# Flamingo layer on one core: own semaphores and double tiles for the query and key parts, normalising and centring on other engines, new stage orders

## The chip, the core and the metric

One NeuronCore of a Trainium2 chip runs the whole program. Its engines are TensorE (PE, with weight loads shown as PEld), VectorE (DVE), ScalarE (ACT), GpSimd (POOL) and SyncE (SP, whose queue issues all DMAs here). Each engine has an instruction stream of its own; streams meet only at semaphores. The metric is the device time of one execution in microseconds (us).

## The reference

The layer is a gated cross-attention followed by a gated ternary FFN, on 128 sequences of 64 tokens of width 128, in float32:

```
q = layernorm(x) @ w_q.T + b_q;  k, v = ctx @ w_k.T + b_k, ctx @ w_v.T + b_v      # 16 heads of 8
scores = einsum('bhqd,bhkd->bhqk', q, k) / sqrt(8); masked where mask == 0
x = x + tanh(g_xattn) * (softmax(scores) @ v) @ w_o.T + b_o under the same gate
h = gelu(bitlinear(layernorm(x), w1, b1));  x = x + tanh(g_ffn) * bitlinear(h, w2, b2)
bitlinear(x, w, b): rmsnorm, tokens rounded to 8 bits by their own maximum, weights to -1, 0, 1
```

## The kernel before, in words

The 128 sequences are cut into 16 chunks c of 8 sequences (512 tokens, four tiles of 128 x 128). A chunk passes some thirty stages, and every engine has a table, `step`, that lists its stages in the order in which it runs them, each with a chunk: `now` = i, `nxt` = i + 1, `new` = i + 2, `later` = i + 3, `far` = i + 4, `mid` = i - 1, `old` = i - 2. `pace` walks i over the chunks. So each engine's order is written out by hand, and the overlap of chunks follows from the five tables and the semaphore waits (`after`, `after_slot`). The steady stretch is one such step per chunk, about 34 us long.

A chunk's way through the stages that matter here:

- LayerNorm of x: `moments` (DVE), `root_norm` (POOL), `normalise` (POOL, L712, four tiles); then on PE `x_transposes` (L495), `project_q` (L508), `ctx_transposes` (L503), `project_k` (L512), `project_v` (L519), with ACT copying out of PSUM (`x_out`, `q_out`, `ctx_out`, `v_out`) and DVE writing k (`k_out`, L985).
- Three-way bfloat16 parts of q and k: `q_parts`, `k_parts` on POOL, four instructions each.
- The spread: SP sends the parts to the tiles `q_s` and `k_s`, where the six products of parts lie below one another as rows of the contraction: `spread_q` (L322, 6 DMAs of 128 KB), `spread_k` (L330, 12 DMAs of 64 KB). All of a chunk's spread DMAs count on one semaphore, `spread_in`, and the parts have one tile each, so the next chunk's parts wait until the whole spread has landed.
- Row maxima: `scores_max` (PE, L437, eight pieces per chunk into two PSUM tiles), `maxima` (DVE, L898, eight reductions), `max_parts` (DVE), `max_transposes` (PE, L545), `max_out` (ACT, L637). SP then sends the maxima as six more rows of `q_s` (`maxima`, L336).
- Scores proper: `scores` (PE, L454, eight pieces), `exponentials` (ACT, L605), `values` (PE, L468, four pieces), `attended` (DVE), `att_transposes`, `project_out` (PE), `residual` (DVE).
- The FFN, one and two steps later: `token_moments`, `centre` (DVE, L943), `token_top`, `token_scale` (DVE), `token_integers` (POOL, L755), `in_transposes`, `hidden` (PE), `gelu`, `squares` (ACT), `hidden_top` (DVE), `hidden_integers` (POOL, L749), `hidden_T` (PE, L479, then ACT, L656), `down` (PE, L486), `result` (DVE, L1017), `store` (SP, L341).

On SP the spread of k for chunk c + 1 stands right behind the maxima of chunk c. The weights are made ternary by `ternary_weights` at step -2, on DVE and PE.

## Time and profile before

| | |
|---|---|
| time, median of 3 runs (lowest, highest) | 650.66 us (647.85, 655.5) |
| profiled execution: its time, its span | 651.02 us, 649.2 us |
| mean granted TensorE clock in it | 0.738 of full speed |
| busy share of the span: PE, PEld, DVE, ACT, POOL | 73%, 52%, 53%, 47%, 48% |
| hardware DMA queue: share of 16 engines' span | 40.5% |

The busy shares are averages over a start, fourteen steady steps and a drain, so none of them says what one step waits for. That is read from the chain of waits and from the timeline of one step. TensorE's clock has two levels, 1.2 and 2.4 GHz; the granted clock of a stretch is the share of the upper one, so 0.5 is 1.2 GHz throughout.

### The profile page before, as it was taken

Reading aid. Unit: us, or ns where it says so; the run is one execution under the profiler, and the core shown is the slowest. Engines: PE = TensorE matmul, PEld = TensorE weight load, DVE = VectorE, ACT = ScalarE, POOL = GpSimd, SP = SyncE. Lnnn points to the kernel's source line nnn. Section 1 sums busy time; section 2 is a strip of 40 time slices with the busy share of each in tenths; the row PEclk is TensorE's granted clock in tenths of the full one; section 3 lists DMA queues with packets and bytes.
Section 4 is the critical chain, followed back from the end, with each engine's and each line's share of the span. In section 5 each row is a group of like instructions: output and inputs, shape, how many; then the busy total and the mean of one; then the engine's idle time right before and its main releaser. Section 6 shows DMA issues by size and latency. Waiting matters only on the chain.

```text
span 649.2 us, 17137 instructions
## 1 busy us (share of the span) xinstructions
PE 472.5 (73%) x6832; PEld 340.3 (52%) x6832; DVE 343.8 (53%) x1083; ACT 303.9 (47%) x559; POOL 313.5 (48%) x412
## 2 busy tenths in 40 slices
PE   0445595959688787869696969696978886779552
PEld 0223473747475656565565657564747564637221
DVE  7263152646557474736474746574655545554331
ACT  0111313463728282836465554656382827263541
POOL 2464260837364646455464647372736444304132
PEclk9999957686958586867778686868685957565555
DMA  3365745444553536354544544455454243100000
GB/s 92 93 102 82 112 71 74 73 78 86 65 81 64 84 72 87 70 72 76 63 86 78 85 78 85 79 86 77 70 65 79 49 59 57 14 19 3 17 16 16
DMA packets 60489, 44.05 MB, mean 68 GB/s; under 512 B 5899, under 2 KB 60155, under 8 KB 60411
## 3 DMA queue, kind: packets, MB, share of 16 engines
q1 hardware_dynamic: 60411, 42.97, 40.5%
q8 instruction: 54, 0.88, 0.6%
q14 instruction: 24, 0.20, 0.1%
HBM read 12.49 MB, written 4.26 MB: 26 GB/s over the span
## 4 chain that ended last, share of the span: by engine, by line
PE 43%; SPq 20%; DMA 16%; issue 8%; DVE 6%; POOL 4%; ACT 2%; DVEq 0%; POOLq 0%; ACTq 0%
SPq L330 17%; DMA k_s<-k_p 15%; PE o_ps L468 12%; PE s_ps L437 9%; PE b_ps L512 4%; PE y_ps L486 4%; PE y_ps L479 3%; PE t_ps L454 2%; SPq L336 2%; PE t_ps L528 2%; DVE k_s L788 2%; DVE row_max L898 1%; ACT maxT L637 1%; PE t_ps L538 1%; DVE max_p L906 1%
## 5 line engine op out<-in xcount | busy, mean ns | idle before, releaser
L898 DVE TENSOR_REDUCE row_max<-s_ps 128x8 f32<-128x512 f32 x128 | 86.2, 689 | 110.2 <-PE s_ps L437 109.3
L605 ACT ACTIVATE probs<-t_ps 128x512 f32<-128x512 f32 x128 | 74.0, 596 | 129.1 <-PE t_ps L454 127.5
L437 PE MATMUL s_ps<-k_s,q_s 99*64 99x128 bf16 x1024 | 66.3, 279 | 67.7 <-DMA k_s<-k_p 66.2
L468 PE MATMUL o_ps<-v_s,probs 128*64 128x18 f32 x2048 | 108.7, 259 | 0.0
L468 PEld LDWEIGHTS o_ps<-v_s,probs 128*64 128x64 f32 x2048 | 104.0, 206 | 5.7 <-issue 5.7
L437 PEld LDWEIGHTS s_ps<-k_s,q_s 99*64 99x64 bf16 x1024 | 44.2, 142 | 93.3 <-DMA k_s<-k_p 68.9
L656 ACT ACTIVATE hqT<-y_ps 128x512 bf16<-128x512 int16 x64 | 38.1, 596 | 76.9 <-PE y_ps L479 76.9
L454 PE MATMUL t_ps<-q_s,k_s 105*64 105x64 bf16 x2048 | 57.9, 218 | 16.6 <-ACT probs L605 9.5
L1017 DVE SCALAR_TENSOR_TENSOR y_t<-y_ps,hs,x_b 128x128 f32<-128x128 f32 x64 | 22.3, 349 | 89.2 <-PE y_ps L486 89.2
L706 POOL TENSOR_TENSOR hs<-hs,minus_half 128x4 f32<-128x4 f32 x16 | 16.2, 1015 | 105.0 <-DVE hs L996 105.0
L454 PEld LDWEIGHTS t_ps<-q_s,k_s 105*64 105x64 bf16 x2048 | 50.1, 132 | 26.1 <-ACT probs L605 11.4
L749 POOL TENSOR_SCALAR hq_f<-hid,hs 128x512 f32<-128x512 f32 x64 | 44.1, 694 | 24.9 <-DVE hs L1009 17.9
L712 POOL TENSOR_SCALAR xn<-x_t,mv,rstd 128x128 f32<-128x128 f32 x64 | 51.3, 812 | 0.1
L719 POOL TENSOR_SCALAR q_p<-q_f 128x512 bf16<-128x512 f32 x16 | 9.9, 621 | 80.9 <-DMA k_s<-k_p 80.9
L479 PE MATMUL y_ps<-ident_b,hq_f 128*128 128x128 bf16 x256 | 33.9, 274 | 17.5 <-POOL hq_f L749 12.3
L991 DVE TENSOR_REDUCE hs<-hid 128x1 f32<-128x512 f32 x64 | 40.8, 677 | 4.5 <-ACT hid L671 4.5
L486 PE MATMUL y_ps<-w2qT,hqT 128*128 128x128 bf16 x256 | 36.6, 292 | 6.9 <-ACT hqT L656 6.9
L650 ACT ACTIVATE square<-hid 128x512 f32<-128x512 f32 x64 | 40.2, 628 | 1.8
L486 PEld LDWEIGHTS y_ps<-w2qT,hqT 128*128 128x128 bf16 x256 | 22.7, 128 | 25.8 <-ACT hqT L656 15.7
L755 POOL TENSOR_SCALAR xq_f<-centred,ln 128x128 f32<-128x128 f32 x64 | 23.2, 379 | 21.9 <-DVE ln L964 21.9
L512 PE MATMUL b_ps<-ctxT,wkT 128*128 128x512 f32 x32 | 32.5, 1120 | 0.0
L508 PE MATMUL a_ps<-xnT,wqT 128*128 128x512 f32 x32 | 23.9, 836 | 10.9 <-ACT xnT L611 10.9
(136 smaller groups left out, 856.1 us busy)
## 6 DMA issues: line engine op xcount, KB each, us to landing
q_s<-q_p SPq DMA_DIRECT2D x96, 128.0 KB
k_s<-k_p SPq DMA_DIRECT2D x192, 64.0 KB
x_t<-in_x SPq DMA_DIRECT2D x16, 256.0 KB, 3.0
ctx_t<-in_ctx SPq DMA_DIRECT2D x16, 256.0 KB, 5.8
out<-y_t SPq DMA_DIRECT2D x16, 256.0 KB, 2.4
keep<-mask_rows_d SPq DMA_DIRECT2D x16, 128.0 KB, 5.3
k_s<-mask_rows_d SPq DMA_DIRECT2D x16, 48.0 KB
q_s<-maxT SPq DMA_DIRECT2D x16, 48.0 KB
```

The costliest lines, as they stand in the source:

```text
L330: sp.dma_start(k_s[c % SPREADS][row:row + DK, i, :, :], k_p[i * S:(i + 1) * S, part, :]).then_inc(done, 16)
L437: last = nc.tensor.matmul(s_ps[f][b * S:(b + 1) * S, n, :, :], q_s[c % SPREADS][0:MAX_ROW, hp, at], k_s[c % SPREADS][0:MAX_ROW, :, hp, at] ...
L454: last = nc.tensor.matmul(t_ps[u % 2][i * S:(i + 1) * S, hp, :], k_s[c % SPREADS][0:ROWS, i, hp, at], q_s[c % SPREADS][0:ROWS, hp, at], st ...
L468: last = nc.tensor.matmul(o_ps[b * S:(b + 1) * S, at:at + VW], probs[j % 2][:, b, hp, :], v_s[c % 2][:, 2 * j + b, hp, :], start=True, sto ...
L479: last = nc.tensor.transpose(qT_ps[:, n * P:(n + 1) * P], low[:, n * P:(n + 1) * P], ident_b[:, :])
L486: last = nc.tensor.matmul(y_out, hqT[j % 2][:, n, :], w2qT[:, n, :], start=(n == 0), stop=(n == HID // P - 1))
L512: nc.tensor.matmul(b_ps[:, :], wkT[:, :], ctxT[:, :], start=True, stop=True).then_inc(k_done, 1)
L605: nc.scalar.activation(probs[(u // 2) % 2][:, u % 2, :, :], t_ps[u % 2][:, :, :], ACT.Exp)\
L712: nc.gpsimd.tensor_scalar(xn[:, j, :], x_t[c % X_SLOTS][:, j, :], mv1[c % 2][:, j, 0:1], rstd1[:, j:j + 1], ALU.subtract, ALU.mult).then_i ...
L749: nc.gpsimd.tensor_scalar(hq_f[j % 2][:, :], hid[:, j, :], hs[:, 5, j:j + 1], ROUND + LOW, ALU.mult, ALU.add).then_inc(hq_ready, 1)
L898: nc.vector.tensor_reduce(row_max[:, j, :, heads].rearrange("p i n -> p n i"), s_ps[f][:, :, :, :], AX.X, ALU.max).then_inc(s_maxed, 1)
L991: nc.vector.tensor_reduce(hs[:, 0, j:j + 1], hid[:, j, :], AX.X, ALU.max, apply_absolute_value=True).then_inc(hs_step, 1)
```

## The change

- Query and key parts: the semaphore `spread_in` becomes `q_in` (6 DMAs) and `k_in` (13 with the mask rows); `q_p` and `k_p` become two tiles each. The parts of chunk c now wait for the spread of chunk c - 2. The working tile `rest` is still one, so `q_parts` and `k_parts` wait for each other.
- `x1` (attended tokens) gets two tiles, `v_s` three, `x_t` eight. Weights and biases of the setup lie in tiles that the loop uses later; `xqT` and `scale_pT` become one tile, copied at once.
- `normalise` moves from POOL to DVE, `centre` from DVE to POOL.
- Every `step` table is new, with chunks as numbers relative to i. `ternary_weights` runs just ahead of the first `scores_max` and `maxima`; the constant rows are sent behind the first load of ctx.

```diff
-SPREAD_DMAS = 3 * len(TERMS) + 1
+Q_DMAS = len(TERMS)
+K_DMAS = 2 * len(TERMS) + 1
 SPREADS = 3
-X_SLOTS = 6
+X_SLOTS = 8
+V_SLOTS = 3
...
-        q_p = sb("q_p", [P, 3, TOK], BF16)
-        k_p = sb("k_p", [P, 3, TOK], BF16)
+        q_p = [sb(f"q_p{i}", [P, 3, TOK], BF16) for i in range(2)]
+        k_p = [sb(f"k_p{i}", [P, 3, TOK], BF16) for i in range(2)]
...
-        v_s = [sb(f"v_s{i}", [P, BATCHES, HP, VW]) for i in range(2)]
+        v_s = [sb(f"v_s{i}", [P, BATCHES, HP, VW]) for i in range(V_SLOTS)]
...
-        x1 = sb("x1", [P, PAIRS, P])
+        x1 = [sb(f"x1{i}", [P, PAIRS, P]) for i in range(2)]
...
-        spread_in = [sem(f"spread_in{i}") for i in range(SPREADS)]
+        q_in = [sem(f"q_in{i}") for i in range(SPREADS)]
+        k_in = [sem(f"k_in{i}") for i in range(SPREADS)]
...
-        def pace(step, setup=None):
-            for i in range(-4, CH + 3):
+        def pace(step):
+            for i in range(-9, CH + 3):
                 step(i)
-                if setup and i in setup:
-                    setup[i]()
...
                 if c == 0:
+                    constant_rows()
...
             def spread_q(c):
-                done = spread_in[c % SPREADS]
+                if c == 0:
+                    out_bias_rows()
+                    bias_rows()
+                done = q_in[c % SPREADS]
...
-                order = ((store, older), (load_x, far), (maxima, now), (spread_k, nxt), (load_ctx, later),
-                         (mask_rows, later), (spread_q, new))
-                for stage, c in order:
+                order = ((load_x, 9), (spread_q, 7), (store, 2), (maxima, 6), (spread_k, 7), (load_ctx, 9),
+                         (mask_rows, 9))
...
-                    after_slot(pe, spread_in, c, 16 * SPREAD_DMAS)
+                    if c == 0:
+                        ternary_weights()
+                    after_slot(pe, q_in, c, 16 * Q_DMAS)
+                    after_slot(pe, k_in, c, 16 * K_DMAS)
...
+                order = ((hidden, -2, 0), (scores_max, 0, 3, 0), (scores_max, 0, 3, 1), (hidden, -2, 1),
+                         (project_out, -1), (max_transposes, 0), (hidden, -2, 2), (hidden, -2, 3), (x_transposes, 2),
...
-                nc.scalar.copy(xqT[:, :], qT_ps)
-                nc.scalar.copy(scale_pT[:, :], scaleT_ps).then_inc(xqT_ready, 1)
+                nc.scalar.copy(xqT[:, :], in_ps).then_inc(xqT_ready, 1)
...
+                order = ((gelu, -2, 1), (squares, -2, 0), (max_out, 0), (gelu, -2, 2), (gelu, -2, 3),
+                         (squares, -2, 1), (x_out, 2), (squares, -2, 2), (ctx_out, 2), (squares, -2, 3), (q_out, 2),
...
-            def normalise(c):
-                after(pool, ln1_rstd, c, 1, 1)
-                after(pool, x_T, c, 1, 0)
-                for j in range(PAIRS):
-                    nc.gpsimd.tensor_scalar(xn[:, j, :], x_t[c % X_SLOTS][:, j, :], mv1[c % 2][:, j, 0:1],
-                                            rstd1[:, j:j + 1], ALU.subtract, ALU.mult).then_inc(xn_ready, 1)
-            def parts_of(src, part, ready, c, sent, done):
-                after(pool, ready, c, 1, 1)
-                after_slot(pool, spread_in, c - 1, 16 * SPREAD_DMAS)
+            def parts_of(src, part, c, sent, done):
...
             def q_parts(c):
-                parts_of(q_f[:, :], q_p, q_ready, c, 0, q_split)
+                after(pool, q_ready, c, 1, 1)
+                after(pool, k_split, c, 1, 0)
+                after_slot(pool, q_in, c - 2, 16 * Q_DMAS)
+                parts_of(q_f[:, :], q_p[c % 2], c, 0, q_split)
             def k_parts(c):
-                parts_of(k_f[:, :], k_p, k_ready, c, 3, k_split)
+                after(pool, k_ready, c, 1, 1)
+                after(pool, q_split, c, 1, 1)
+                after_slot(pool, k_in, c - 2, 16 * K_DMAS)
+                parts_of(k_f[:, :], k_p[c % 2], c, 3, k_split)
...
+            def centre(c):
+                after(pool, ln2_step, c, LN2_STEPS, 2 * PAIRS)
+                after(pool, xq_f_ready, c, PAIRS, 0)
+                for j in range(PAIRS):
+                    nc.gpsimd.tensor_scalar(centred[:, j, :], x1[c % 2][:, j, :], mv2[:, j, 0:1], 0.0,
+                                            ALU.subtract, ALU.add).then_inc(centred_ready, 1)
...
+                order = ((k_parts, 4), (centre, 2), (root_hidden, 1), (base_out, 1), (hidden_integers, 1, 0),
+                         (hidden_integers, 1, 1), (root_token, 2), (hidden_integers, 1, 2), (hidden_integers, 1, 3),
+                         (q_parts, 5), (token_integers, 2), (root_norm, 6))
...
+            def normalise(c):
+                after(dve, ln1_rstd, c, 1, 1)
+                after(dve, x_T, c, 1, 0)
+                for j in range(PAIRS):
+                    nc.vector.tensor_scalar(xn[:, j, :], x_t[c % X_SLOTS][:, j, :], mv1[:, j, 0:1],
+                                            rstd1[:, j:j + 1], ALU.subtract, ALU.mult).then_inc(xn_ready, 1)
+                if c == 0:
+                    bias_parts(slice(0, HID), 9)
...
-                after(dve, x1b2_ready, c, 1, 0)
+                after(dve, x1b2_ready, c - 1, 1, 0)
+                after(dve, centred_ready, c - 1, PAIRS, 0)
...
-            def centre(c):
+            def token_var(c):
                 after(dve, ln2_step, c, LN2_STEPS, 2 * PAIRS)
                 nc.vector.tensor_scalar(ln2[:, 0, :], mv2[:, :, 1], RMS_EPS * EPS / (1.0 + RMS_EPS), None, ALU.add)\
                   .then_inc(ln2_var, 1)
-                after(dve, xq_f_ready, c, PAIRS, 0)
-                for j in range(PAIRS):
-                    last = nc.vector.tensor_scalar(centred[:, j, :], x1[:, j, :], mv2[:, j, 0:1], None, ALU.subtract)
-                last.then_inc(centred_ready, 1)
...
+                order = ((maxima, 0, 2, 1), (maxima, 0, 3, 0), (maxima, 0, 3, 1), (max_parts, 0), (normalise, 2),
+                         (residual, -1), (token_moments, -1), (hidden_top, -2, 0), (hidden_top, -2, 1),
```

The tables tell little by themselves; three places of the streams follow. Names in the rows are tiles: `s_ps<-k_s,q_s` is `scores_max`, `t_ps<-q_s,k_s` is `scores`, `o_ps` is `values`, `y_ps<-ident_b,hq_f` is `hidden_T`, `y_ps<-w2qT,hqT` is `down`, `y_ps<-ident_b,xq` is `in_transposes`, `w1qT` and `b_rows` are `hidden`.

PE in a steady step, from the first piece of the next chunk's `scores_max` on, before:

```order
L437 MATMUL s_ps<-k_s,q_s 64x128 x8
L468 MATMUL o_ps<-v_s,probs 64x18 x16
L486 MATMUL y_ps<-w2qT,hqT 128x128 x4
L437 MATMUL s_ps<-k_s,q_s 64x128 x16
L454 MATMUL t_ps<-q_s,k_s 64x64 x32
L479 MATMUL y_ps<-ident_b,hq_f 128x128 x4
L468 MATMUL o_ps<-v_s,probs 64x18 x16
L486 MATMUL y_ps<-w2qT,hqT 128x128 x4
L468 MATMUL o_ps<-v_s,probs 64x18 x16
L479 MATMUL y_ps<-ident_b,hq_f 128x128 x4
L512 MATMUL b_ps<-ctxT,wkT 128x512
L486 MATMUL y_ps<-w2qT,hqT 128x128 x4
```

PE at the same place now:

```order
L449 MATMUL s_ps<-k_s,q_s 64x128 x8
L491 MATMUL y_ps<-ident_b,hq_f 128x128 x4
L480 MATMUL o_ps<-v_s,probs 64x18 x16
L498 MATMUL y_ps<-w2qT,hqT 128x128 x4
L449 MATMUL s_ps<-k_s,q_s 64x128 x16
L491 MATMUL y_ps<-ident_b,hq_f 128x128 x4
L449 MATMUL s_ps<-k_s,q_s 64x128 x8
L498 MATMUL y_ps<-w2qT,hqT 128x128 x4
L449 MATMUL s_ps<-k_s,q_s 64x128 x8
L568 MATMUL y_ps<-ident_b,xq 128x128 x4
L569 MATMUL y_ps<-ident_b,scale_p 128x128
L449 MATMUL s_ps<-k_s,q_s 64x128 x8
```

Two pieces of `scores`, two of the three `values` and `project_k` no longer stand behind the first piece of `scores_max`; they stand ahead of it.

PE from the transposes of the maxima on, before and then now:

```order
L545 MATMUL s_ps<-ident_b,max_p 48x128 x4
L571 MATMUL a_ps<-w1qT,xqT 128x512
L573 MATMUL a_ps<-b_rows,scale_pT 128x512
L495 MATMUL a_ps<-ident,xn 128x128 x4
L508 MATMUL a_ps<-xnT,wqT 128x512
L503 MATMUL b_ps<-ident,ctx_t 128x128 x4
L454 MATMUL t_ps<-q_s,k_s 64x64 x32
L519 MATMUL a_ps<-wvT,ctxT 64x64 x16
L454 MATMUL t_ps<-q_s,k_s 64x64 x16
```

```order
L557 MATMUL s_ps<-ident_b,max_p 48x128 x4
L583 MATMUL b_ps<-w1qT,xqT 128x512
L585 MATMUL b_ps<-b_rows,xqT 128x512
L583 MATMUL a_ps<-w1qT,xqT 128x512
L585 MATMUL a_ps<-b_rows,xqT 128x512
L507 MATMUL a_ps<-ident,xn 128x128 x4
L515 MATMUL b_ps<-ident,ctx_t 128x128 x4
L520 MATMUL a_ps<-xnT,wqT 128x512
L524 MATMUL b_ps<-ctxT,wkT 128x512
L466 MATMUL t_ps<-q_s,k_s 64x64 x32
```

Two pieces of `hidden` instead of one, and `project_k`, now stand between the transposes of the maxima and the first `scores`.

SP in a steady step, before and then now:

```order
L299 DMA x_t<-in_x 128x4x128
L336 DMA q_s<-maxT 6x8x512
L330 DMA k_s<-k_p 8x8x512 x12
L303 DMA ctx_t<-in_ctx 128x4x128
L309 DMA keep<-mask_rows_d 128x512
L312 DMA k_s<-mask_rows_d 3x16x512
L322 DMA q_s<-q_p 16x8x512 x6
L341 DMA out<-y_t 128x4x128
```

```order
L304 DMA x_t<-in_x 128x4x128
L331 DMA q_s<-q_p 16x8x512 x6
L350 DMA out<-y_t 128x4x128
L345 DMA q_s<-maxT 6x8x512
L339 DMA k_s<-k_p 8x8x512 x12
L308 DMA ctx_t<-in_ctx 128x4x128
L315 DMA keep<-mask_rows_d 128x512
L318 DMA k_s<-mask_rows_d 3x16x512
```

The load of x moved ahead of the spread of q; the maxima are still followed at once by the next chunk's spread of k.

## Rows read from the trace of the kernel before

**Rows 1.** The page's chain that ended last, shares of the span by line.

```profile
SPq L330 17%; DMA k_s<-k_p 15%; PE o_ps L468 12%; PE s_ps L437 9%; PE b_ps L512 4%; PE y_ps L486 4%; PE y_ps L479 3%; PE t_ps L454 2%; SPq L336 2%; PE t_ps L528 2%; DVE k_s L788 2%; DVE row_max L898 1%; ACT maxT L637 1%; PE t_ps L538 1%; DVE max_p L906 1%
```

**Rows 2.** Timeline of PE: start us, us, line, operation, count, idle before and releaser.

```profile
80.88 0.64 PE L437 MATMUL s_ps<-k_s,q_s 99*64 99x128 bf16 x8 [4.67 <-DMA k_s<-k_p]
...
319.37 0.64 PE L437 MATMUL s_ps<-k_s,q_s 99*64 99x128 bf16 x8 [5.25 <-DMA k_s<-k_p]
...
338.27 0.40 PE L545 MATMUL s_ps<-ident_b,max_p 128*48 128x128 bf16 x4 [0.30 <-DVE max_p L913]
...
352.69 0.41 PE L437 MATMUL s_ps<-k_s,q_s 99*64 99x128 bf16 x8 [3.40 <-DMA k_s<-k_p]
...
556.13 0.64 PE L437 MATMUL s_ps<-k_s,q_s 99*64 99x128 bf16 x8 [2.72 <-DMA k_s<-k_p]
...
577.50 0.62 PE L545 MATMUL s_ps<-ident_b,max_p 128*48 128x128 bf16 x4
```

**Rows 3.** Timeline of SP's queue over one step.

```profile
304.31 0.78 SPq L336 DMA_DIRECT2D q_s<-maxT  x1
305.13 7.81 SPq L330 DMA_DIRECT2D k_s<-k_p  x12
...
324.38 4.17 SPq L322 DMA_DIRECT2D q_s<-q_p  x6
...
339.31 0.78 SPq L336 DMA_DIRECT2D q_s<-maxT  x1
```

**Rows 4.** Windows, one steady step: us, busy of PE, PEld, DVE, ACT, POOL, granted clock.

```profile
332.00:365.00 33.00, 26.69 (x431) 19.50 (x428) 20.47 (x65) 19.00 (x35) 19.30 (x25) 0.81 0.49 81
```

**Rows 5.** Windows, short stretches of steady steps, same columns.

```profile
200.40:202.10 1.70, 0.63 (x4) 0.42 (x4) 1.70 (x6) 1.50 (x4) 0.00 (x0) 1.00 0.10 29
...
203.80:205.50 1.70, 1.70 (x38) 1.37 (x39) 1.06 (x4) 1.49 (x3) 1.01 (x1) 0.50 0.58 78
```

**Rows 6.** Timeline of PE: one `values` piece at either clock level.

```profile
346.86 1.09 PE L468 MATMUL o_ps<-v_s,probs 128*64 128x18 f32 x32
...
357.37 1.90 PE L468 MATMUL o_ps<-v_s,probs 128*64 128x18 f32 x32
```

**Rows 7.** Timeline of ACT: the first `hidden_T` copy after the maxima's transposes at 338.27.

```profile
346.92 0.59 ACT L656 ACTIVATE hqT<-y_ps 128x512 bf16<-128x512 int16 x1
```

**Rows 8.** Groups of instructions by line: count, busy us, mean ns of one, idle before.

```profile
L898 DVE TENSOR_REDUCE row_max<-s_ps 128x8 f32<-128x512 f32 x128 | 86.2, 689 | 110.2 <-PE s_ps L437 109.3
...
L1017 DVE SCALAR_TENSOR_TENSOR y_t<-y_ps,hs,x_b 128x128 f32<-128x128 f32 x64 | 22.3, 349 | 89.2 <-PE y_ps L486 89.2
...
L888 DVE TENSOR_TENSOR att<-o_ps,inv_sum 128x256 f32<-128x256 f32 x32 | 13.6, 424 | 1.1
...
L884 DVE RECIPROCAL inv_sum<-o_ps 128x32 f32<-128x32 f32 x32 | 11.5, 358 | 23.8 <-PE o_ps L468 23.8
```

**Rows 9.** Timeline of DVE: first and last of the 10 instructions of `token_scale`, then `max_parts`.

```profile
323.46 0.51 DVE L956 TENSOR_TENSOR ln<-ln 128x4 f32<-128x4 f32 x1
...
325.51 0.30 DVE L978 TENSOR_TENSOR scale_p<-inv_scale,scale_p 128x4 bf16<-128x4 f32 x1
...
370.24 0.20 DVE L906 TENSOR_SCALAR max_p<-row_max 128x64 bf16<-128x64 f32 x1
...
370.96 0.23 DVE L913 TENSOR_TENSOR max_p<-max_rest,max_p 128x64 bf16<-128x64 f32 x1
```

**Rows 10.** Tile xn: its writer, duration ns min/median/max, first and last start, forms.

```profile
L712 POOL TENSOR_SCALAR xn<-x_t,mv,rstd x64: 782/796/1335, 19.4 to 499.9; 128x128 f32<-128x128 f32 x64
```

**Rows 11.** Groups by line, as in Rows 8: one POOL group, one DVE group.

```profile
L755 POOL TENSOR_SCALAR xq_f<-centred,ln 128x128 f32<-128x128 f32 x64 | 23.2, 379 | 21.9 <-DVE ln L964 21.9
...
L943 DVE TENSOR_SCALAR centred<-x,mv 128x128 f32<-128x128 f32 x64 | 13.9, 280 | 0.0
```

**Rows 12.** Timeline of SP's queue in the start.

```profile
22.26 2.83 SPq L370 DMA_DIRECT2D mask_rows_d<-mask_p  x4
...
42.53 7.87 SPq L330 DMA_DIRECT2D k_s<-k_p  x12
```

More of the change, by code:

```diff
@@ L123, in flamingo_kernel @@
         stats1 = sb("stats1", [P, PAIRS, 6])
-        mv1 = [sb(f"mv1{i}", [P, PAIRS, 2]) for i in range(2)]
+        mv1 = sb("mv1", [P, PAIRS, 2])
         var1 = sb("var1", [P, PAIRS])
@@ L387, in step @@
             def step(i):
-                older, old, mid, now, nxt, new, later, far = (i + n for n in range(-3, 5))
-                order = ((store, older), (load_x, far), (maxima, now), (spread_k, nxt), (load_ctx, later),
-                         (mask_rows, later), (spread_q, new))
-                for stage, c in order:
+                order = ((load_x, 9), (spread_q, 7), (store, 2), (maxima, 6), (spread_k, 7), (load_ctx, 9),
+                         (mask_rows, 9))
+                for stage, ahead in order:
+                    c = i + ahead
                     if 0 <= c < CH and not (stage == load_x and c == 0):
                         stage(c)
-            pace(step, {-4: constant_rows, -3: out_bias_rows, -2: bias_rows})
+            pace(step)
             for i in range(2):
@@ L589, in step @@
+                for stage, ahead, *part in order:
+                    c = i + ahead
                     if 0 <= c < CH:
                         stage(c, *part)
-            pace(step, {-2: ternary_weights})
+            pace(step)
         @block.scalar
@@ L770, in step @@
             def step(i):
-                older, old, mid, now, nxt, new, later, far = (i + n for n in range(-3, 5))
-                order = ((q_parts, new), (hidden_integers, old, 3), (token_integers, mid), (base_out, mid),
-                         (normalise, later), (k_parts, new), (root_norm, far), (root_hidden, mid),
-                         (hidden_integers, mid, 0), (hidden_integers, mid, 1), (hidden_integers, mid, 2),
-                         (root_token, now))
-                for stage, c, *part in order:
+                order = ((k_parts, 4), (centre, 2), (root_hidden, 1), (base_out, 1), (hidden_integers, 1, 0),
+                         (hidden_integers, 1, 1), (root_token, 2), (hidden_integers, 1, 2), (hidden_integers, 1, 3),
+                         (q_parts, 5), (token_integers, 2), (root_norm, 6))
+                for stage, ahead, *part in order:
+                    c = i + ahead
                     if 0 <= c < CH:
```

121 lines of the change are left out of this document (58 added, 63 removed).

## The prediction

> **What bounds the kernel now.** I read the chain of waits first. It ends on no engine: 17% of it is SP issuing the spread of k (L330) and 15% that spread in flight [rows 1]. So a steady step is a loop through SP and the DMA engines, and its length is what counts. The timeline of PE gives it. The first piece of `scores_max`, which waits for the spread, starts at 80.88 for chunk 1 and at 556.13 for chunk 15 [rows 2]: 14 steps of 33.95 us. Ahead of them lie 80.9 us of start, behind them 21.4 us to the transposes of the last maxima (577.50) and 71.7 us of drain to the span's end at 649.2.
>
> The loop in one step: `scores_max` starts at 319.37, the transposes of the maxima at 338.27, 18.9 us later; the next `scores_max` at 352.69, 14.4 us after that [rows 2]. The second part is the loop's fixed piece: SP sends the maxima 1.04 us after the transposes (339.31), then takes 7.81 us to issue the spread of k [rows 3], and the data land some 5 to 6 us later. As a mean over the 14 steps it is 33.95 - 18.9 = 15.05 us. In the first part PE is not waiting for `scores_max` alone: its order puts `values`, `scores`, `down` and `project_k` between the eight pieces. In the fixed piece, on the other hand, PE runs out of work and stands still for 2.7 to 5.3 us [rows 2]. No engine is full: a step of 33 us holds 26.7 us of PE, 20.5 of DVE, 19.0 of ACT and 19.3 of POOL [rows 4], and PE's figure contains work at the lower clock.
>
> **The change, part by part.**
>
> *Stage orders on PE.* SP's order still has the spread of k for the next chunk behind the maxima of this one, so the fixed piece stays at 15.05 us. What shrinks is the first part. All eight `scores` and three of four `values` now run inside the fixed piece, and between the first `scores_max` and the transposes stand only the other `scores_max`, one `values`, two `hidden_T` and `down`, and short matmuls. That stretch is then set by DVE. From the first `result` on, DVE has in its order: four `result` of 0.35 (1.4), `k_out` (a 128x512 read of PSUM like `row_max`, 0.7), two `attended` of 0.42 + 0.36 (1.6), `row_max` 8 x 0.69 (5.5) [rows 8], `token_scale` from 323.46 to 325.81 (2.35) and `max_parts` from 370.24 to 371.19 (0.95) [rows 9]: 12.5 us.
>
> When does the first `result` come? It waits for `down`, which waits for the `hidden_T` copy on ACT. Now that copy ends 346.92 + 0.59 - 338.27 = 9.24 us after the transposes of the maxima [rows 2, 7]. The new ACT order puts one more `gelu` and one more exponential ahead of it, 128x512 each like the copy: 2 x 0.6 = 1.2. On PE the first `values` now stands ahead of `hidden_T`: 1.1 at the upper clock [rows 6], so the copy ends at 11.5. `down` stands behind the second `values`, which starts with the copy: 0.5 more; `down` itself is four 128-column matmuls like the transposes, 0.4 [rows 2]. First `result` at 12.4, end of the step at 12.4 + 12.5 = 24.9, with half a microsecond for the hops between engines **25.4 us**. The loop through the spread gives nearly the same: 15.05 + DVE's last 8 to 10 us behind the first `row_max` = 23 to 25. Both bind, so a later spread would show at once.
>
> *Clock.* The granted clock in the old step was 0.81 [rows 4]. Half-clock work costs: a `values` record takes 1.90 us against 1.09, factor 1.74 [rows 6]. The lower level set in after PE stood still, and there was a second kind of drop: with PE busy 0.63 of 1.70 us at 200.4 (waits on ACT around `x_transposes`), it ran at 0.50 from 203.8 on for two such slices [rows 5]. The new step has no wait of 3 us, but these small ones remain. I take one such drop per step: 3.4 us at half clock lose 3.4 x (1 - 1/1.74) = 1.4 us. Bounds: none lost, 25.4; all of the stretch of `scores`, `values`, `hidden_T` and `down` at half clock. That is some 15 us of PE at the upper level; less what hides under ACT and DVE I count four `values` (3.2) and twice as much for the rest, 6.4 at most: 31.8. I take **26.8 us** per step.
>
> *Normalise to DVE, centre to POOL.* DVE gains 4 x 0.28 and loses as much [rows 11]: nothing. POOL loses 4 x 0.80 = 3.2 [rows 10] and gains 4 centrings, bounded by 0.38 (one pointer scalar, as in L755) and 0.80 (L712) [rows 10, 11]: 1.5 to 3.2; I take 1.5, since the new instruction has L755's operands. POOL's 19.3 us become about 17.6 of 26.8. Its work is covered, with little slack in one place: `q_parts` and `token_integers` come behind `hidden_integers`, and `in_transposes`, in the middle of `scores_max` on PE, waits for the latter. By the same sums that slack is about 0.7 us.
> The longest normalising took 1.335 us against a median of 0.796 [rows 10], so something on the chip can lengthen a POOL instruction. The Trainium skill (GPSIMD Engine Reference, Key points) says that GpSimd shares its SBUF interfaces with VectorE and contends with instructions in a 2-port mode or with two SBUF inputs; by that, normalising on VectorE would slow GpSimd beside it. The rows can't tell what ran beside that longest one, but its size bounds such a loss, and it is in a rival below.
>
> *Own semaphores, two tile sets.* The parts no longer wait for the previous spread. In the old step that wait was POOL's, not the loop's: nothing gained in itself, but it lets `q_parts` run early. What is added: `k_parts` and `q_parts` wait for each other, 3.6 us of POOL each, covered; on SP the spread of q (4.17 us [rows 3]) now waits for `q_parts` just ahead of the maxima. By my sums the parts end 18 us into a step, the spread of q is issued by 22, the maxima are due at 26.4: covered by 4 us. Two `x1` tiles, three `v_s`, eight `x_t`, the single `in_out` copy: off the loop, nothing.
>
> *Start.* The constant rows end at 25.1 (22.26 + 2.83) as before, and SP starts the first spread of k at 42.53 [rows 12], 17.4 us later. Of these the spread of q is 4.2 [rows 3] and the rest loads and rows of masks and biases; with ctx loaded ahead of them I estimate 14.4 us, so a spread at 39.5: 3 us earlier. Chunk 1 then starts at 78. Bounds: no gain, or twice it.
>
> *Drain.* Same stages, same order, no next chunk to hide: 71.7 us stay; the piece before it is 10 us instead of 21.4.
>
> **Sum.** 78 + 14 x 26.8 + 10 + 71.7 = 534.9 us of span, and 1.8 us around it as in the profiled execution (651.02 against 649.2): **537 us**. That execution is 0.4 us above the median of the runs shown, which changes nothing.
>
> **Rivals.**
> 1. *The clock stays low through `scores` and `values`.* For: the `values` piece at 357.37 ran at the lower level though PE had worked since 352.69 [rows 2, 6]. Against: the one at 346.86, among the same stages, had the upper level [rows 6], ahead of the stop instead of behind it, and there the new order puts them. Step 31.8: 78 + 445.2 + 81.7 + 1.8 = 607 us.
> 2. *POOL is late.* Centring costs 0.80 instead of 0.38 (+1.7), and two POOL instructions a step take the 0.54 more that the longest normalising took (1.335 - 0.796 [rows 10], +1.1); less the slack of 0.7 that is +2.1 per step, 28.9, 566 us. For: that one long instruction; against: the median, at which nearly all ran. The port rule of the GPSIMD Engine Reference in the Trainium skill, cited above, speaks for it too.
> 3. *Nothing is gained:* the loop through SP is as long as before, because `scores_max` waits for some other stage of its new neighbours (`in_transposes`, `hidden`) as long as it did for `values`. Step about 34, 647 us. Against: these neighbours are short and their inputs are early by the sums.
> 4. *Slower: PE becomes the bound at the lower clock throughout.* A step's 26.7 us of PE at 0.81 is about 22 us at the upper level, 38 at the lower. If the denser order never wins the upper level, the step is 38: 78 + 532 + 81.7 + 1.8 = 694 us. It turns slower at (651 - 161.5) / 14 = 35 us a step, so most of every step would have to run at 1.2 GHz. Against: the dense matmuls (`hidden`, `project_out`, `scores_max`) ran at the upper level in every old step, even behind a stop of 5 us.
>
> **Chances.** Forecast 0.68, rivals 0.14, 0.10, 0.04 and 0.04. The likeliest case alone has 510 to 560 us (steps of 25 to 28.5). The range reaches to rival 2 and most of the way to 1: 508 to 590 us. About 1% is what a measurement here tells from no change; faster 0.93, within it 0.03, slower 0.04.
>
> **What would show it.** In the new profile: the first `scores_max` of successive chunks 25 to 28.5 us apart; from it to the transposes of the maxima about 10 us, from there to the next about 15 to 17; PE's waits on the spread of k gone or under 1.5 us; DVE busy about three quarters of a step, its waits on `scores_max` small; granted clock of steady steps above 0.85; chunk 1 starting near 78. Wrong it would be if the stops on the spread of k stay at 3 us or more (the fixed piece grew), if PE is at 0.5 in most of a step (rivals 1, 4), or if POOL's `token_integers` are what `in_transposes` waits for (rival 2).

## The result, and the profile after

| | before | changed |
|---|---|---|
| time, median (lowest, highest) | 653.08 us (647.85, 658.23) | 616.75 us (611.3, 625.32) |
| ratio to before, 95% interval | | 0.9395, 0.926 to 0.9529 |
| profiled execution: time, span | 651.02, 649.2 us | 620.99, 619.2 us |
| granted TensorE clock in it | 0.738 | 0.671 |
| busy share: PE, DVE, ACT, POOL | 73, 53, 47, 48% | 78, 60, 49, 50% |

The forecast was 537 us with a range of 508 to 590. The change is faster, but by a third of what was forecast, and the clock went down instead of up. Ratios here are taken between those runs of each kernel that lie within 1.5% of its fastest, so they need not be the quotient of the medians, and the profiled execution of the changed kernel is one of its slower ones.

The chain of waits of the changed kernel answers to [rows 1]. First its shares by engine, then by line:

```profile
PE 63%; issue 10%; DVE 9%; ACT 8%; SPq 5%; DMA 3%; POOL 1%; DVEq 0%; ACTq 0%; POOLq 0%
PE o_ps L480 12%; PE s_ps L449 8%; PE t_ps L466 5%; PE y_ps L498 5%; PE t_ps L550 5%; PE y_ps L491 4%; PE a_ps L520 4%; PE t_ps L540 3%; ACT hqT L667 3%; ACT probs L616 3%; PE b_ps L524 2%; PE b_ps L585 2%; PE a_ps L507 2%; PE a_ps L585 2%; PE b_ps L583 2%
```

The issue of the spread of k (17%) and its flight (15%) are gone from the chain. PE carries 63% of it, spread over nearly all of its lines: an engine that is late by a little in many places, not in one stage. What PE waited for, before and then now (us in total, times, longest):

```profile
PE s_ps L437 <- DMA k_s<-k_p: 66.2, 16, 7.1
```

```profile
PE s_ps L449 <- DMA k_s<-k_p: 6.5, 1, 6.5
```

So the stop that the change aimed at went away; the one wait that is left is that of the first chunk. Yet the step hardly shrank. The timeline of PE after, to be laid beside [rows 2] (start us, us, line, operation, count, idle before):

```profile
79.00 0.62 PE L449 MATMUL s_ps<-k_s,q_s 99*64 99x128 bf16 x8
...
313.28 0.62 PE L557 MATMUL s_ps<-ident_b,max_p 128*48 128x128 bf16 x4
...
333.16 0.62 PE L449 MATMUL s_ps<-k_s,q_s 99*64 99x128 bf16 x8
...
347.33 0.62 PE L557 MATMUL s_ps<-ident_b,max_p 128*48 128x128 bf16 x4
...
533.16 0.62 PE L449 MATMUL s_ps<-k_s,q_s 99*64 99x128 bf16 x8
...
545.73 0.40 PE L557 MATMUL s_ps<-ident_b,max_p 128*48 128x128 bf16 x4 [0.41 <-DVE max_p L935]
```

From chunk 1's `scores_max` (79.00) to chunk 15's (533.16) are 14 steps of 32.44 us, against 33.95 before and 26.8 in the forecast. From the transposes of the maxima to the next `scores_max` PE takes 19.9 us (forecast 15 to 17), from there to the transposes 14.2 (forecast 10), and it never stops for more than 1.1 us at a time on that way. The windows of that step say why (us, busy time of PE, PEld, DVE, ACT, POOL, granted clock, DMA):

```profile
313.28:347.33 34.05, 30.65 (x427) 21.28 (x426) 21.37 (x65) 19.16 (x34) 18.86 (x25) 0.65 0.53 78
313.28:320.50 7.22, 6.35 (x19) 3.13 (x19) 4.01 (x15) 4.86 (x11) 2.81 (x4) 0.50 0.29 52
320.50:331.00 10.50, 8.09 (x241) 6.42 (x240) 5.37 (x21) 6.60 (x11) 7.02 (x9) 0.99 0.64 84
331.00:347.33 16.33, 16.21 (x170) 11.73 (x169) 11.98 (x31) 7.70 (x13) 9.04 (x13) 0.50 0.56 85
```

Only 10.5 of 34 us run at 2.4 GHz. The level falls at 331 us behind short stops, which the forecast had charged with one short drop a step:

```profile
324.29 0.93 PE L466 MATMUL t_ps<-q_s,k_s 105*64 105x64 bf16 x32 [1.10 <-ACT probs L616]
...
328.74 0.38 PE L491 MATMUL y_ps<-ident_b,hq_f 128*128 128x128 bf16 x4 [0.26 <-DVE y_t L1037]
...
330.43 0.53 PE L466 MATMUL t_ps<-q_s,k_s 105*64 105x64 bf16 x21 [1.00 <-issue]
```

In the last of the windows PE is busy for 16.21 of 16.33 us and stays at 1.2 GHz all the same. With the factor of 1.74 between the levels [rows 6], those 23.55 us at the lower level cost 23.55 x (1 - 1/1.74) = 10.0 us. That is an estimate of what PE would save, not of the step: steps that keep the upper level throughout take 28 us in e1 and e10 below, fillers included. The old step of [rows 4], at 0.81, was one of the better ones. Over all steady steps, from the transposes of chunk 2 to those of chunk 15, before and then now:

```profile
129.75:577.50 447.75, 358.93 (x5495) 263.98 (x5495) 256.73 (x819) 244.41 (x450) 234.58 (x307) 0.74 0.44 71
```

```profile
115.69:545.73 430.04, 381.48 (x5496) 263.77 (x5495) 277.44 (x819) 244.43 (x436) 236.03 (x315) 0.67 0.51 74
```

The same 13 steps got 17.7 us shorter. PE stands still for 40.3 us less in them (48.6 instead of 88.8, span less busy time), but with the same matmuls it is busy 22.6 us longer. Of the 30 us that the span lost, 17.7 lie here, 12.0 in the first two steps (transposes of chunk 0 to chunk 2: 66.86 to 129.75 before, 64.84 to 115.69 now), 2.0 ahead of them, and the drain gave back 1.8. In these first two steps most of the FFN is still missing (381 matmuls in the first, 427 in a full step), and there the stop that went away shortens the step: the first took 30.12 us with PE busy for 24.47, and now takes 24.38 with 22.33, at a level as low as elsewhere (0.72 and 0.64).

### The profile page after: what moved, and what is told of

It is laid out like the page before. It is cut to its first block, busy times and chain, and to the rows that moved or that the text cites. A ratio compares the mean times of both kernels' runs of the same rounds, so it can differ in the third digit from the quotient of the medians.

```text
span 619.2 us, 17171 instructions
## 1 busy us (share of the span) xinstructions
PE 485.9 (78%) x6832; PEld 335.4 (54%) x6832; DVE 370.8 (60%) x1085; ACT 304.1 (49%) x543; POOL 306.9 (50%) x413
## 4 chain that ended last, share of the span: by engine, by line
PE 63%; issue 10%; DVE 9%; ACT 8%; SPq 5%; DMA 3%; POOL 1%; DVEq 0%; ACTq 0%; POOLq 0%
PE o_ps L480 12%; PE s_ps L449 8%; PE t_ps L466 5%; PE y_ps L498 5%; PE t_ps L550 5%; PE y_ps L491 4%; PE a_ps L520 4%; PE t_ps L540 3%; ACT hqT L667 3%; ACT probs L616 3%; PE b_ps L524 2%; PE b_ps L585 2%; PE a_ps L507 2%; PE a_ps L585 2%; PE b_ps L583 2%
## 5 line engine op out<-in xcount | busy, mean ns | idle before, releaser
L763 POOL TENSOR_SCALAR centred<-x,mv 128x128 f32<-128x128 f32 x64 | 44.9, 718 | 143.3 <-DVE mv L959 143.3
L480 PE MATMUL o_ps<-v_s,probs 128*64 128x18 f32 x2048 | 91.9, 236 | 5.5 <-issue 5.2
L480 PEld LDWEIGHTS o_ps<-v_s,probs 128*64 128x64 f32 x2048 | 85.6, 172 | 12.0 <-issue 9.2
L449 PE MATMUL s_ps<-k_s,q_s 99*64 99x128 bf16 x1024 | 72.2, 301 | 20.3 <-DVE row_max L920 10.3
L616 ACT ACTIVATE probs<-t_ps 128x512 f32<-128x512 f32 x128 | 71.1, 596 | 31.8 <-PE t_ps L466 30.0
L449 PEld LDWEIGHTS s_ps<-k_s,q_s 99*64 99x64 bf16 x1024 | 49.7, 156 | 40.1 <-issue 24.1
L491 PE MATMUL y_ps<-ident_b,hq_f 128*128 128x128 bf16 x256 | 33.2, 272 | 20.4 <-POOL hq_f L756 14.2
L507 PE MATMUL a_ps<-ident,xn 128*128 128x128 f32 x64 | 16.6, 411 | 24.7 <-DVE xn L895 14.2
L491 PEld LDWEIGHTS y_ps<-ident_b,hq_f 128*128 128x128 bf16 x256 | 19.2, 117 | 28.8 <-POOL hq_f L756 15.9
L550 PE MATMUL t_ps<-woT,attT 128*128 128x128 f32 x128 | 31.4, 422 | 0.0
L550 PEld LDWEIGHTS t_ps<-woT,attT 128*128 128x128 f32 x128 | 26.9, 311 | 6.6 <-issue 6.6
L520 PE MATMUL a_ps<-xnT,wqT 128*128 128x512 f32 x32 | 29.4, 1018 | 0.5 <-ACT xnT L622 0.5
```

Source lines behind the costliest of these rows:

```text
L449: last = nc.tensor.matmul(s_ps[f][b * S:(b + 1) * S, n, :, :], q_s[c % SPREADS][0:MAX_ROW, hp, at], k_s[c % SPREADS][0:MAX_ROW, :, hp, at] ...
L480: last = nc.tensor.matmul(o_ps[b * S:(b + 1) * S, at:at + VW], probs[j % 2][:, b, hp, :], v_s[c % V_SLOTS][:, 2 * j + b, hp, :], start=Tru ...
L491: last = nc.tensor.transpose(qT_ps[:, n * P:(n + 1) * P], low[:, n * P:(n + 1) * P], ident_b[:, :])
L520: nc.tensor.matmul(a_ps[:, :], wqT[:, :], xnT[:, :], start=True, stop=True).then_inc(q_done, 1)
L550: last = nc.tensor.matmul(wo_ps[:, j * P:(j + 1) * P], attT[:, j * P:(j + 1) * P], woT[:, :], start=False, stop=(j == PAIRS - 1))
L616: nc.scalar.activation(probs[(u // 2) % 2][:, u % 2, :, :], t_ps[u % 2][:, :, :], ACT.Exp)\
```

## The experiments

Each expectation names its own rivals by a letter. Theory C, throughout: the time is in the clock. PE's level falls in the stretch of `scores` and `values`, and all that comes after runs at half speed until it rises again. Its rivals at the start: PE is full by work and order (W); GpSimd or the exchange of stages is in the way (P); the semaphores and tile sets carry what gain there is (S).

### Dense matmuls that do nothing

If the level is the cause, work that is of no use should make the kernel faster. Each filler is one matmul of 128x512 in bfloat16 into a PSUM tile that later work overwrites.

```diff
+            def dense(to, times):
+                for _ in range(times):
+                    nc.tensor.matmul(to, ident_b[:, :], w1qT[:, :], start=True, stop=True)
...
             def scores(c, u):
...
                 after(pe, exp_done, c, BATCHES, u - 1)
+                dense(t_ps[u % 2][:, :, :].rearrange("p n q -> p (n q)"), 1)
```

> The changed kernel with one dense matmul (128x512, bf16, ident_b by w1qT, overwritten by what follows) ahead of each of the eight pieces of `scores`. Theory C (the clock): in the new step PE is the bound because it runs at 1.2 GHz for 20 to 24 of 33 us, and the level falls in the stretch of `scores` and `values`, whose matmuls are small. Denser work there keeps the upper level longer: step from 33 to about 29 to 30 us, 565 to 580 us in all, granted clock 0.80 or more, although 128 matmuls are added. Rival W (work and waits): PE is the bound by what it has to do and by the order, and the level is the same whatever is added: 8 x 0.43 us at the lower level = 3.4 us more per step, 645 to 670 us, clock 0.67 as before.

Measured: 625.72 us (620.45 to 632.2), ratio 0.9513 (0.941 to 0.9616), clock 0.737 instead of 0.671. Neither theory's number: the level rose, and what it gave seems to have gone into the eight fillers; the time can't be told from that of the change (0.9395, 0.926 to 0.9529). One of its steps keeps the level throughout and shows what a step takes then with few fillers (columns as above):

```profile
111.80:139.65 27.85, 23.38 (x430) 16.17 (x434) 21.23 (x66) 18.86 (x35) 18.91 (x25) 1.00 0.62 86
```

PE is not full in it (23.38 of 27.85 us), so it is not PE's work alone that keeps such a step at 28 us.

e2 adds the same line ahead of each `scores_max`, into `s_ps[f]`.

> As e1, and one more dense matmul ahead of each of the eight pieces of `scores_max` (16 a step). Theory C: the level hardly falls any more, granted clock 0.9 or more; the step is then DVE's chain, 25.4 to 27 us, 535 to 555 us. Rival W: 16 x 0.43 = 6.9 us more per step, 700 to 730 us. Between them (level rises only in part): 580 to 620 us.

Measured: 596.47 us (586.13 to 601.67), which is 0.906 of the median of the kernel before on the same chip (there is no interval for it), clock 0.845. All four runs are faster than the fastest of the changed kernel (611.3), with 256 matmuls more. W is out (700 to 730). Theory C's own numbers were missed too (535 to 555 us, clock 0.9): it is the case between them, in which the level rises only in part. Steps without a drop are 28.8 us long (272.21 to 300.98 and 459.64 to 488.40), the others from chunk 2 on 30 to 39.

e10 puts the fillers ahead of the waits, into tiles that are free there, so that they fill PE's short stops:

```diff
+            s_free = s_ps[1][:, :, :, :].rearrange("p n b k -> p (n b k)")
+            t_free = t_ps[1][:, :, :].rearrange("p n q -> p (n q)")
...
+                if c and (j or f):
+                    dense(t_free, 1)
                 after(pe, s_maxed, c, 2 * PAIRS, 2 * j + f - 1)
...
+                dense(s_free, 1)
                 after(pe, exp_done, c, BATCHES, u - 1)
...
+                if c >= 4:
+                    dense(s_free, 4)
                 after(pe, hid_ready, c - 4, PAIRS, PAIRS)
```

> The changed kernel with 19 dense matmuls a step, each ahead of a wait instead of behind it and into a PSUM tile that is free there: one ahead of each `scores` and of seven of eight `scores_max`, four ahead of the wait of `x_transposes` (0.87 us). Theory C: they fill the short stops of PE instead of delaying what follows, so the level falls less often than in e2: granted clock 0.92 or more, steps of 27.5 to 29 us, 555 to 580 us. Rival W: as e2 or worse, since 19 matmuls are more PE work than 16: 595 to 620 us.

Measured: 579.99 us (574.06 to 584.52), ratio 0.8797 (0.8686 to 0.8909), clock 0.849: the time that theory C expected, with a clock below its 0.92. Undisturbed steps are 28.1 us, of which PE is busy for 26.7, fillers included; DVE's first `result` starts at 360.94, 13.2 us into the step below. Such a step beside a disturbed one shows the price of the level (columns as above):

```profile
347.72:375.78 28.06, 26.71 (x446) 16.95 (x446) 21.22 (x66) 18.99 (x35) 18.82 (x25) 1.00 0.64 95
403.83:441.27 37.44, 36.72 (x446) 22.83 (x446) 22.17 (x69) 19.33 (x36) 18.83 (x25) 0.68 0.42 64
```

The same 446 matmuls take 9.4 us longer. In the second of these steps the level fell behind a stop of 0.43 us inside a group of `values`, and in an earlier step behind one of 2.82, both with a releaser that the profile doesn't show:

```profile
276.42 0.47 PE L490 MATMUL o_ps<-v_s,probs 128*64 128x18 f32 x11 [2.82 <-issue]
...
416.78 0.54 PE L490 MATMUL o_ps<-v_s,probs 128*64 128x18 f32 x10 [0.43 <-issue]
...
417.25 0.61 PE L508 MATMUL y_ps<-w2qT,hqT 128*128 128x128 bf16 x4
```

The four matmuls of the last row take 0.40 us at the upper level (0.61 here).

e14 is e10 with `dense(s_free, 2)` ahead of each `scores`.

> e10_fill_ahead with two dense matmuls ahead of each `scores` instead of one (27 a step). Theory C: PE's stops of 0.4 to 2.8 us in `scores` and `values`, after which e10's level fell at 154, 277 and 417 us, weigh less; fewer drops, clock above 0.90, but 8 x 0.21 = 1.7 us more of PE in each step: steps of 28.5 to 29.5 us, 565 to 585 us. Rival W: PE is full already in e10 (26.7 of 28.1 us), so all 1.7 us come on top: steps of 29.8, 595 to 610 us.

Measured: 568.49 us (566.48 to 578.32), ratio 0.8671 (0.8637 to 0.8705), clock 0.915. The page's row of the granted clock in 40 slices, of before, of the changed kernel and of e14:

```profile
PEclk9999957686958586867778686868685957565555
```

```profile
PEclk9975657565758595776866565868577685575655
```

```profile
PEclk9966599999999999999999999999999997986555
```

With 27 fillers the level does not drop once in eleven steps. They are 29.1 us long, but for two of 29.7 and 30.0 (29.27 as a mean), and PE is then full (28.37 of 29.22 us):

```profile
144.19:466.15 321.96, 311.57 (x4983) 189.47 (x4983) 228.15 (x706) 209.63 (x375) 206.02 (x274) 1.00 0.58 88
348.70:377.92 29.22, 28.37 (x454) 17.29 (x454) 20.80 (x66) 19.06 (x35) 18.82 (x25) 1.00 0.57 91
```

### Does any work do?

e12 replaces each dense matmul of e10 by eight small ones of the shape of `scores`:

```diff
-                    nc.tensor.matmul(to, ident_b[:, :], w1qT[:, :], start=True, stop=True)
+                    nc.tensor.matmul(to[0:S, at], ident_b[0:ROWS, 0:S], w1qT[0:ROWS, at], start=True, stop=True)
```

> e10_fill_ahead with each dense matmul (128 rows, 128 columns of weights, 512 columns moved) replaced by eight small ones (105 rows, 64 columns of weights, 64 columns moved each), the shape of `scores`, at the same places and about the same time of PE. Theory D (what counts is how much of the array the work fills, so that the stretch of `scores` and `values` falls by its own shape): the level is as low as without fillers, clock 0.66 to 0.72, 620 to 660 us. Rival B (any work counts that keeps PE busy, so the stops alone make the level fall): as e10, clock 0.84 or more, 572 to 592 us.

Measured: 610.01 us (604.06 to 612.09), ratio 0.9292 (0.921 to 0.9374), clock 0.797. The windows of the 13 steady steps of e10 and then of e12:

```profile
111.53:505.83 394.30, 373.69 (x5737) 236.98 (x5737) 272.26 (x822) 244.68 (x438) 235.79 (x315) 0.90 0.53 81
```

```profile
119.28:533.25 413.97, 385.06 (x7440) 296.28 (x7439) 270.06 (x819) 242.53 (x436) 236.26 (x315) 0.84 0.52 77
```

It lies between the two theories. Small matmuls raise the level from 0.67 to 0.84 over these steps, dense ones at the same places to 0.90; against the change (0.9395) the gain of the small ones lies within the intervals. So neither theory alone is right: work of any kind at these places raises the level, and dense work raises it more. Why it does is not shown. PE also stands longer in e12 than in e10 (28.9 us in the 13 steps against 20.6, span less busy time), so the kind of work and what is left of the stops are not told apart.

### The kernel before with fillers

```diff
                 if j == 0 and f == 0:
-                    after_slot(pe, spread_in, c, 16 * SPREAD_DMAS)
                     after(pe, maxT_ready, c, 1, 0)
+                    if c >= 2:
+                        after(pe, s_maxed, c, 2 * PAIRS, -1)
+                        dense(s_ps[0][:, :, :, :].rearrange("p n b k -> p (n b k)"), 16)
+                    after_slot(pe, spread_in, c, 16 * SPREAD_DMAS)
```

> The kernel before, with 16 dense matmuls (128x512, bf16, 0.21 us each at the upper level) ahead of the wait on the spread of k in the first piece of `scores_max`, from chunk 2 on: they fill the stop of 3 to 5 us. Theory C: the level no longer falls in the stop, the stretch from `scores_max` to the transposes of the maxima shrinks from 18.9 to about 14 us, the fixed piece of 15 us stays; step 29 to 30 us, 590 to 605 us. Rival W: the stop only gets filled, 648 to 656 us; if the fillers outlast the stop, some us more.

Measured: 615.49 us (609.58 to 626.57), ratio 0.9354 (0.927 to 0.9438), clock 0.85. Sixteen matmuls without use in the stop do as much for the old kernel as the whole change (0.9395), with nothing about the spread touched. Both theories' ranges were missed (590 to 605, 648 to 656): the level still falls in most steps, and the 13 steady ones (129.17 to 540.83) are 31.7 us as a mean. A step of it that keeps the level throughout:

```profile
318.32:346.74 28.42, 24.43 (x440) 16.85 (x442) 19.85 (x66) 18.42 (x36) 17.55 (x25) 1.00 0.56 93
```

PE in it, the first `scores_max` and the next transposes of the maxima:

```profile
332.73 0.41 PE L444 MATMUL s_ps<-k_s,q_s 99*64 99x128 bf16 x8
...
346.74 0.40 PE L552 MATMUL s_ps<-ident_b,max_p 128*48 128x128 bf16 x4 [0.16 <-DVE max_p L920]
```

So the fixed piece is 14.4 us and the first part 14.0, as theory C had expected of them; it was 18.9 us behind a stop of 5.25, at the lower level [rows 2]. With the level held the old order makes a step of 28.4 us, and the new one a step of 27.9 (e1) or 28.1 (e10): the fillers differ (16, 8 and 19), but the order by itself gains about half a microsecond at the most.

e13 adds one filler ahead of each `scores` of that kernel.

> e4_before_fill (the kernel before, 16 dense matmuls in the stop, 615 us) with one more ahead of each piece of `scores` from chunk 2 on. Theory C: the old order too is mostly a matter of the level; its undisturbed steps in e4 are 28.4 to 29.2 us, so with fewer drops 590 to 605 us, clock 0.88 or more. Rival O (the old order's loop of 15 us plus what DVE has between binds at 30 us or more, and the added matmuls lengthen it): 612 to 630 us.

Measured: 625.24 us (625.1 to 628.36), ratio 0.9559 (0.9522 to 0.9596): slower than e4, as rival O said. In the step shown the level is nearly held, and the step is longer than e4's undisturbed one by more than the eight fillers (8 x 0.21 = 1.7 us):

```profile
193.00:224.10 31.10, 28.63 (x450) 18.34 (x450) 20.35 (x66) 19.04 (x36) 19.29 (x26) 0.95 0.59 85
```

The new orders take 27 fillers in 29.1 us without a drop, the old ones 24 in 31.1. That room for fillers, not a shorter step in itself, is what the new orders are seen to give. The comparison isn't quite even: e13's eight added fillers stand behind the wait of `scores`, e14's ahead of it, and the old orders with fillers placed as in e14 were not run. With the level left to itself the new orders bring 1.4 us a step (34.4 to 33.1, the two windows of 13 steps above).

### Parts of the change undone

e5 puts normalising back on GpSimd and centring on VectorE:

```diff
-                order = ((k_parts, 4), (centre, 2), (root_hidden, 1), (base_out, 1), (hidden_integers, 1, 0),
+                order = ((normalise, 5), (k_parts, 4), (root_hidden, 1), (base_out, 1), (hidden_integers, 1, 0),
...
-                         (residual, -1), (token_moments, -1), (hidden_top, -2, 0), (hidden_top, -2, 1),
+                         (residual, -1), (token_moments, -1), (centre, -1), (hidden_top, -2, 0), (hidden_top, -2, 1),
```

> The changed kernel with normalising back on GpSimd and centring back on VectorE, all else as changed. Theory C: PE is the bound, so an exchange on engines with slack moves nothing: 606 to 622 us, level low for the same share. Rival P (GpSimd is slow at centring, 0.72 us each, or shares a port with VectorE, and its lateness is in the step): 4 x 0.72 us leave GpSimd and 4 x 0.80 come, so gains or losses of 1 us a step at the most, 600 to 632 us, with PE waiting visibly on `hq_f` or `xq` in one of the two kernels.

Measured: 615.44 us (613.5 to 624.5), ratio 0.9373 (0.93 to 0.9446): no difference from the change (0.9395). The time alone can't tell C from P, whose ranges overlap, but PE's waits can: in e5 and in the changed kernel alike it waits for `hq_f` twice, 14.2 us in all, and never for POOL's `xq`.

e9 lets the parts wait for the spread one chunk back instead of two:

```diff
-                after_slot(pool, q_in, c - 2, 16 * Q_DMAS)
+                after_slot(pool, q_in, c - 1, 16 * Q_DMAS)
...
-                after_slot(pool, k_in, c - 2, 16 * K_DMAS)
+                after_slot(pool, k_in, c - 1, 16 * K_DMAS)
```

> The changed kernel with the parts of q and k waiting for the spread of the chunk ahead (c - 1, as one tile set would) instead of c - 2. Theory C: GpSimd waits a few us more in places where it has slack, PE is the bound: 606 to 622 us, no change. Rival S (the two tile sets carry the gain, since a part that waits for the spread delays the next spread as in the loop of before): step back towards 34 us, 635 to 655 us, with PE waiting for the spread of k again.

Measured: 616.25 us (607.99 to 627.74), ratio 0.939 (0.9264 to 0.9515): no difference, and PE waits for the spread of k only once, for the first chunk (5.3 us). In the new orders the second tile set is not what the time hangs on.

### Other orders

e8 moves `project_k` on PE behind the first `values`, with no work added:

```diff
-                         (ctx_transposes, 2), (project_q, 2), (project_k, 2), (scores, 0, 0), (scores, 0, 1),
-                         (project_v, 2), (scores, 0, 2), (scores, 0, 3), (values, 0, 0), (scores, 0, 4),
+                         (ctx_transposes, 2), (project_q, 2), (scores, 0, 0), (scores, 0, 1),
+                         (project_v, 2), (scores, 0, 2), (scores, 0, 3), (values, 0, 0), (project_k, 2), (scores, 0, 4),
```

> The changed kernel without any added work; on PE `project_k` (two passes of 128x512, 0.9 us at the upper level) moves from ahead of `scores` to behind the first `values`. Theory C: it is dense work put into the stretch where the level falls, so the upper level lasts longer there, but it leaves the stretch in which the level rises: granted clock 0.69 to 0.74, 596 to 612 us. Rival W (same work, other place): 612 to 622 us; if k then comes late for `k_parts`, up to 640.

Measured: 606.68 us (600.22 to 611.88), ratio 0.9252 (0.9137 to 0.9367), clock 0.697. It lies where theory C put it, but its interval overlaps that of the change: a hint, not a proof.

e7 is e2 with `(token_integers, 2), (q_parts, 5)` in this order on GpSimd. It asks for a smaller thing: in the new step `token_scale` on DVE takes 3.7 us instead of 2.35 [rows 9]. The timelines of DVE (two of its ten instructions) and then of POOL in e2:

```profile
477.10 0.38 DVE L988 TENSOR_SCALAR in_scale<-ln,w_inv 128x4 f32<-128x4 f32 x1
...
477.73 1.00 DVE L996 CAST scale_p<-inv_scale 128x12 bf16<-128x12 f32 x1
```

```profile
477.54 1.16 POOL L732 TENSOR_TENSOR q_p<-rest,q_p 128x512 bf16<-128x512 f32 x1
```

The cast, 0.18 us before, ends at 478.73, when the two-input instruction of `q_parts` ends (478.70).

> e2_fill16 with `token_integers` ahead of `q_parts` on GpSimd, as before the change. In e2's steps without a drop of the clock (28.8 us) DVE is the loop: 13.6 us to the first `result`, 15.2 from there, of which `token_scale` takes 3.7 instead of 2.35, with a cast of 128x12 at 1.00 us that took 0.18 before. Theory P: these short DVE instructions are held up by the two-input instructions of `q_parts` that now run beside them on GpSimd; with the order turned round the cast falls back to 0.18 to 0.33, the step to about 27.5, 575 to 588 us in all. Rival N (the cast is slow for another reason, or DVE's stretch is covered): step 28.8, 588 to 602 us. Rival L (`q_parts` two us later makes the spread late): steps over 29, waits on the spread of k or q.

Measured: 593.5 us (590.13 to 610.1), ratio 0.906 (0.8937 to 0.9183), inside theory N's range; its runs overlap e2's (586.13 to 601.67): no gain to be seen. The cast was mended, and the collision moved to `max_parts`, beside `k_parts`. That instruction took 0.59 us in the median of the kernel before too, where [rows 9] show one of the short ones. DVE in e7, then POOL:

```profile
413.02 0.18 DVE L996 CAST scale_p<-inv_scale 128x12 bf16<-128x12 f32 x1
...
422.67 1.00 DVE L934 TENSOR_SCALAR max_p<-row_max 128x64 bf16<-128x64 f32 x1
```

```profile
422.46 1.16 POOL L732 TENSOR_TENSOR k_p<-rest,k_p 128x512 bf16<-128x512 f32 x1
```

So the mechanism of P is borne out (twice the DVE instruction ends within 0.05 us of POOL's, and it gets short when POOL's is moved away), and its worth in the total is not.

e11 is e10 with the moves of e7 and e8 together.

> e10_fill_ahead (580 us) with two more moves: `project_k` behind the first `values` (e8) and `token_integers` ahead of `q_parts` on GpSimd (e7). Theory C: the first puts more dense work where the level falls, the second takes 1.3 us from DVE's `token_scale`; undisturbed steps 27 to 28 us instead of 28.1, fewer drops, 558 to 574 us. Rival S (the moves cost what they give: k later for `k_parts`, `max_parts` held up by `k_parts` as in e7): 576 to 590 us.

Measured: 577.48 us (574.82 to 580.32), ratio 0.8819 (0.8762 to 0.8876), clock 0.885: in rival S's range and no better than e10 (0.8797). Its steps are 28.3 to 28.5 us and hold the level from 178 to 462 us; PE now waits for DVE's `max_parts` 14 times (13.3 us in all). Of all kernels e14 is the fastest, ahead of both that this case began with.

## Why the prediction was wrong, point by point

- **What bounds the kernel before:** the loop through SP and the spread was read rightly as what a step waits for, and the change removed it (66.2 us of waits became 6.5). But the length of the first part, 18.9 us, was put down to PE's order. e4 shows that 4.9 us of it were the level: with the stop filled and the order untouched it is 14.0.
- **Clock, the step that failed.** The prediction took the lower level for something that follows a stop of PE, saw that the stops of 3 us would go, and charged one short drop, 1.4 us a step. In the step shown 23.55 of 34.05 us ran at the lower level. With the level held a step takes 27.9 us (e1) to 28.1 (e10), fillers included, and the steady steps took 33.1: the term is 5 us or more, not 1.4. The new orders put `scores`, `values`, `hidden_T` and `down` in one stretch; the level falls there behind stops of about 1 us, and returns late. The prediction's own sign of being wrong, PE at 0.5 in most of a step (rivals 1 and 4), came.
- **What the miss adds up to:** 14 steps of 32.44 instead of 26.8 us are 79 of the 84 us between the profiled span, 619.2, and the sum's 534.9. Of the 6.3 us by which a steady step of 33.1 is too long, the clock has 3.6 or more and the stretch bound by DVE, forecast at 25.4, at most 2.7: two terms were too small, the clock's by more.
- **The bound of that term** (31.8 us, rival 1, 607 us) was too low as well. As its words stand, 3.2 us for `values` and twice as much for the rest, it would be 25.4 + 9.6 = 35.0; 31.8 has 6.4 alone. It also let the level come back for `scores_max`, `project_out`, `hidden` and the projections. These ran at 0.50 too (331 to 347 us and 313 to 320). Rival 1 named the mechanism, with a chance of 0.14.
- **What spoke against rival 4:** the dense matmuls, it said, had run at the upper level in every old step. For `hidden` that was so, but it did not carry over to the new orders; for `scores_max` it was wrong, by the 0.64 us behind the stop against 0.41 [rows 2]. One `hidden` matmul before and then now, from 130 to 545 us (duration in ns, min/median/max):

```profile
L571 PE MATMUL a_ps<-w1qT,xqT x25: 389/390/390, 130.1 to 541.1; 128*128 128x512 bf16 x25
```

```profile
L583 PE MATMUL a_ps<-w1qT,xqT x25: 389/606/607, 148.8 to 543.5; 128*128 128x512 bf16 x25
```

- **Rivals 2 and 3:** `in_transposes` waited 1.1 us in the whole run, and never for POOL, so POOL was not late. Rival 3's 647 us does not follow from its terms: a step of 34 and the old piece of 21.4 ahead of the drain give 649, the new piece of 10 gives 637.5.
- **DVE's chain:** in an undisturbed step of e10 the first `result` comes at 13.2 us (forecast 12.4) and the chain behind it takes 14.8 (forecast 12.5): `token_scale` is held up by `q_parts` (3.7 instead of 2.35), and DVE waits 0.8 for the second `down` and 1.05 for the last `scores_max`. So with the level held the step is 28, not 25.4, fillers included. PE with its fillers is nearly full in that step, but not in e1's of 27.85; what the step would be without fillers at the upper level no run shows.
- **Normalise and centre:** centring takes 0.717 us on GpSimd, not 0.38; 2.9 us a step instead of the 1.5 taken, inside the bounds, and covered, as e5 shows. In the rows of e2 and e7 GpSimd holds up VectorE, the other way round than the prediction feared.
- **Own semaphores, two tile sets:** nothing gained in itself, as forecast (e9, for the two tile sets).
- **Start and drain:** chunk 1 at 79.00 (forecast 78), drain 73.5 (71.7), the piece ahead of it 12.6 (10). That the kernel got faster was forecast rightly, but 12.0 of the 30 us came in the first two steps, which the sum does not set apart. There the mechanism worked as told; in the steady steps PE's longer busy time took back 22.6 of the 40.3 us.

The Trainium skill (TensorE: Matmul & The Clock Gate, HAM oscillation) explains the fall by waits that leave PE idle. The trace of the kernel before agrees behind its longest stops (0.64 us for the first piece of `scores_max` behind 5.25 us, 0.41 at the upper level [rows 2]); the row of 331 to 347 us, busy and at 0.50, shows that the absence of stops is not enough to bring the level back within 16 us.
